# A graph layer in f32 on one core: setup and hooks reordered, and GpSimd in place of ScalarE issues two quadrants of adj

## The diff under test

In setup the copies of x come in eight parts, the later six issued by SyncE alone; ScalarE issues none of adj, which GpSimd does for quadrants 2 and 3, both first fills (between its squarings of x) and refills (a loop that waits for the slot to be multiplied). The quadrants of the two issuers have their own semaphores. The squares of u go to slot 5, a place for each step of a half (`u_squared`), so this slot is filled only after the last sum. The number stages, the early transposes (four in place of six) and the rows of L stand at other steps. In the loop `front(m)`, the lift and the projection of the even block and the load of x rows, comes ahead of the other hooks, the store moves from unit 16 to 20, and the load of x rows from 19 to 21.

```diff
-X_PARTS = 4
+X_PARTS = 8
+JUNK_SLOT = IN_SLOTS - 3
-QUADS_OF_ACT = (2, 3)
+QUADS_OF_POOL = (2, 3)
+X_OF_BOTH = 2
-TURNED_EARLY = 6
+TURNED_EARLY = 4
+TURNS_AT = 12
-PAIR_ACT = dict(lift=0, v_tanh=4, log=7, tanh=10, store=16)
+PAIR_ACT = dict(lift=0, v_tanh=4, log=7, tanh=10, store=20)
-EVEN_PE, EVEN_ACT, LOAD_X = 17, 16, 19
-LAST_ACT = dict(v_tanh=19, log=22, tanh=24, store=30)
+EVEN_PE, EVEN_ACT, LOAD_X = 17, 16, 21
+LAST_ACT = dict(v_tanh=21, log=23, tanh=25, store=31)
...
+        u_squared = a_in[JUNK_SLOT][:, :, :].rearrange("p g c -> p (g c)").rearrange("p (t d) -> p t d", d=D)
+        step_landed_pool = [sem(f"step_landed_pool_{i}") for i in range(IN_SLOTS)]
...
-                eng.dma_start(a_in[slot][R * q:R * (q + 1), :, :], adj_v[m, j, k, q]).then_inc(step_landed[slot], DMA)
+                landed = step_landed if q in QUADS_OF_SP else step_landed_pool
+                eng.dma_start(a_in[slot][R * q:R * (q + 1), :, :], adj_v[m, j, k, q]).then_inc(landed[slot], DMA)
...
-                hooks = list(hooks) + front(m)
+                hooks = front(m) + list(hooks)
...
         def _(sp):
             for n in range(X_PARTS):
-                load_x_part(sp, n, QUADS_OF_SP)
+                load_x_part(sp, n, range(QUADS) if n >= X_OF_BOTH else QUADS_OF_SP)
...
+                    if m == 0 and s == JUNK_SLOT:
+                        sp.wait_ge(u_reduced, PERIOD)
...
                 reduce_u(g)
-                if g >= PART_UNITS:
-                    at = g - PART_UNITS
-                    if at < len(early):
-                        early[at]()
-                    if at < TURNED_EARLY:
-                        turn(0, at)
-            L_rows(0)
-            L_rows(1)
+                run(zip((7, 7, 10, 11, 12, 15), early), g)
+                if 0 <= g - TURNS_AT < TURNED_EARLY:
+                    turn(0, g - TURNS_AT)
             first = []
+            for w in range(4):
+                L_rows(w)
...
-            def refills(m, n):
-                if n % 2 == 0:
-                    s = n // 2 - 1 + IN_SLOTS
-                    pair, s = m + s // PAIR_STEPS, s % PAIR_STEPS
-                    if pair < PAIRS and (pair, s) >= (0, IN_SLOTS):
-                        act.wait_ge(unit_multiplied, PAIR_UNITS * pair + 2 * (s - IN_SLOTS) + 2)
-                        load_adj(act, pair, s, QUADS_OF_ACT)
...
-                wait(act, u_reduced, g)
-                if g == 0:
-                    act.wait_ge(bias_done, 5)
-                a.activation(squared[:, :, :].rearrange("p (k t) f -> p k t f", k=2), u, ACT.Square)\
-                    .then_inc(u_taken, 1)
+                wait(act, u_reduced, g - PART_UNITS + 1)
+                a.activation(u_squared[:, first:first + UNIT_TILES, :].rearrange("p (k t) f -> p k t f", k=2), u,
+                             ACT.Square).then_inc(u_taken, 1)
...
-                if g < X_SLOTS[0]:
-                    load_adj(act, 0, g, QUADS_OF_ACT)
-                run(zip((10, 12, 14), early), g)
-            act.wait_ge(x_squared, PERIOD)
-            for s in range(*X_SLOTS):
-                load_adj(act, 0, s, QUADS_OF_ACT)
+                run(zip((10, 11, 15), early), g)
...
                 g_e.tensor_tensor(y[:, tiles, :], x_all[:, tiles, :], x_all[:, tiles, :], ALU.mult)\
                     .then_inc(x_squared, 1)
+                if g % 3 == 0 and g > 0:
+                    load_adj(pool, 0, g // 3 - 1, QUADS_OF_POOL)
+            for m in range(PAIRS):
+                for s in range(PAIR_STEPS):
+                    if (m, s) >= (0, JUNK_SLOT):
+                        if m == 0 and s == JUNK_SLOT:
+                            pool.wait_ge(u_reduced, PERIOD)
+                        if m == 0 and s == X_SLOTS[0]:
+                            pool.wait_ge(x_turned, PERIOD)
+                            pool.wait_ge(x_squared, PERIOD)
+                        wait(pool, unit_multiplied, PAIR_UNITS * m + 2 * (s - IN_SLOTS) + 2)
+                        load_adj(pool, m, s, QUADS_OF_POOL)
...
-            pe.wait_ge(embed_in, 2 * DMA)
-            pe.wait_ge(layer_in, 3 * DMA)
             pe.wait_ge(consts_set, 2)
```

More of the change, by code:

```diff
@@ L229, in _ @@
             for n in range(X_PARTS):
-                load_x_part(sp, n, QUADS_OF_SP)
+                load_x_part(sp, n, range(QUADS) if n >= X_OF_BOTH else QUADS_OF_SP)
             for m in range(PAIRS):
                 for s in range(PAIR_STEPS):
-                    slot = s % IN_SLOTS
+                    if m == 0 and s == JUNK_SLOT:
+                        sp.wait_ge(u_reduced, PERIOD)
                     if m == 0 and s == X_SLOTS[0]:
@@ L245, in turn @@
                 slot, at = place(n)
-                dve.wait_ge(step_landed[slot], QUADS * DMA * ((PAIR_STEPS * m + n // 2) // IN_SLOTS + 1))
+                uses = (PAIR_STEPS * m + n // 2) // IN_SLOTS + 1
+                dve.wait_ge(step_landed[slot], len(QUADS_OF_SP) * DMA * uses)
+                dve.wait_ge(step_landed_pool[slot], len(QUADS_OF_POOL) * DMA * uses)
                 unit = a_in[slot][:, :, at:at + UNIT_COLS]
@@ L321, in reduce_u @@
                 dve.wait_ge(u_taken, g + 1)
-                v.tensor_reduce(out=N.sq[:, N.n + first:N.n + first + UNIT_TILES], in_=squared[:, :, :], axis=AXIS.X,
-                                op=ALU.add).then_inc(u_reduced, 1)
+                v.tensor_reduce(out=N.sq[:, N.n + first:N.n + first + UNIT_TILES],
+                                in_=u_squared[:, first:first + UNIT_TILES, :], axis=AXIS.X, op=ALU.add)\
+                    .then_inc(u_reduced, 1)
             def L_rows(w):
@@ L483, in _ @@
                 reduce_u(g)
-                if g >= PART_UNITS:
-                    at = g - PART_UNITS
-                    if at < len(early):
-                        early[at]()
-                    if at < TURNED_EARLY:
-                        turn(0, at)
-            L_rows(0)
-            L_rows(1)
+                run(zip((7, 7, 10, 11, 12, 15), early), g)
+                if 0 <= g - TURNS_AT < TURNED_EARLY:
+                    turn(0, g - TURNS_AT)
             first = []
+            for w in range(4):
+                L_rows(w)
             for i, stage in enumerate(late):
-                first += [(TURNED_EARLY + i, stage), (TURNED_EARLY + i, lambda i=i: L_rows(2 + i))]
+                first.append((TURNED_EARLY + i, stage))
+            for i in range(4, PART_UNITS):
+                first.append((TURNED_EARLY + i - 4, lambda i=i: L_rows(i)))
             for i in range(PART_UNITS):
@@ L501, in _ @@
             a = nc.scalar
-            def refills(m, n):
-                if n % 2 == 0:
-                    s = n // 2 - 1 + IN_SLOTS
-                    pair, s = m + s // PAIR_STEPS, s % PAIR_STEPS
-                    if pair < PAIRS and (pair, s) >= (0, IN_SLOTS):
-                        act.wait_ge(unit_multiplied, PAIR_UNITS * pair + 2 * (s - IN_SLOTS) + 2)
-                        load_adj(act, pair, s, QUADS_OF_ACT)
             def blocks(m, hooks):
                 for n in range(PAIR_UNITS):
-                    refills(m, n)
                     run(hooks, n)
@@ L613, in _ @@
                 .then_inc(embed_in, DMA)
[L614 to L620, removed]
+            load_x_part(act, 0, QUADS_OF_POOL)
+            act.dma_start(w_x[:, 0:D], layer[0:P, :]).then_inc(layer_in, DMA)
+            act.dma_start(b_layer[:, :], layer_bias.rearrange("(a n) -> a n", a=1).to_broadcast([P, D]))\
+                .then_inc(layer_in, DMA)
+            act.dma_start(w_v[:, 0:D], layer[P:2 * P, :]).then_inc(layer_in, DMA)
+            for n in range(1, X_OF_BOTH):
+                load_x_part(act, n, QUADS_OF_POOL)
             early, late = number_stages(0), number_stages(1)
@@ L690, in project_all_x @@
                         if k == 0:
-                            pe.wait_ge(bias_done, 5)
+                            pe.wait_ge(embed_in, 2 * DMA)
+                            pe.wait_ge(bias_done, 2)
                         wait(pe, u_taken, k - 1)
@@ L696, in project_all_x @@
                         last.then_inc(u_made, 1)
+                        if k == 0:
+                            pe.wait_ge(layer_in, 3 * DMA)
+                            pe.wait_ge(bias_done, 5)
                         wait(pe, px_taken, k)
```

## The computation

```python
h = h_mul(x, embed)                      # exp_map_zero(log_map_zero(x) @ W)
h = h_add(h, embed_bias[None, :])
neigh = exp_map_zero(adj @ log_map_zero(h))
out = h_mul(jnp.concatenate((x, neigh), axis=1), layer)
out = h_add(out, layer_bias[None, :])
x = _layernorm(x + out, axis=-1)
```

## The kernel as it stood

| | before |
|---|---|
| median of 3 runs | 1096.88 us (1093.71 to 1099.27) |
| the profiled execution | 1093.22 us, its span 1091.4 us |
| first product with adj (L671) starts at | 94.65 us |
| last product with adj ends, ScalarE lifts the last block at | 1061.60 us |
| TensorE busy, 0 to 30, 30 to 60, 60 to 90 us | 11.16, 21.37, 17.89 us |
| TensorE busy, 400 to 1000 us | 581.9 of 600 us, granted clock 0.97 |
| DMA, 60 to 90 us; 400 to 1000 us | 73 GB/s; 285 GB/s |

### Its profile

The page is one execution under the profiler, slowest core; times in us unless marked ns, Lnnn a source line. Parts: engine busy times, 40 slices in busy tenths (PEclk is TensorE's granted clock), DMA queues, the critical chain, the costliest instruction groups (busy, mean ns, idle before and its releaser), DMA issues.

```text
span 1091.4 us, 7953 instructions
## 1 busy us (share of the span) xinstructions
PE 986.6 (90%) x2624; PEld 480.5 (44%) x2624; DVE 830.8 (76%) x1531; ACT 136.2 (12%) x314; POOL 16.9 (2%) x22
## 2 busy tenths in 40 slices
PE   3667999999799989999899989998999989998990
PEld 3563444544444444444444444443444444443440
DVE  2388999489964998299955999199946998299846
ACT  2465210010100110001000010011000010011111
POOL 4100000000000000000000000000000000000000
PEclk9886999999899989999899989999899989999895
DMA  9946999999999999999999999999999999999000
GB/s 252 339 81 134 263 317 301 335 278 295 258 301 294 273 290 271 304 271 298 251 302 291 276 284 288 305 261 308 260 301 292 279 268 303 306 252 318 12 10 10
DMA packets 297273, 281.89 MB, mean 258 GB/s; under 512 B 9872, under 2 KB 297232, under 8 KB 297232
## 3 DMA queue, kind: packets, MB, share of 16 engines
q10 hardware_dynamic: 157712, 145.05, 49.9%
q1 hardware_dynamic: 139520, 136.33, 47.9%
HBM read 277.15 MB, written 4.19 MB: 258 GB/s over the span
## 4 chain that ended last, share of the span: by engine, by line
PE 56%; DVE 33%; ACTq 5%; ACT 4%; issue 2%; DVEq 0%
PE psum L671 51%; DVE a_in L248 16%; PE psum L712 3%; ACTq L192 2%; ACT y L598 2%; DVE y L433 2%; DVE y L402 1%; DVE x_rows L428 1%; ACTq L603 1%; ACTq L197 1%; DVE v_numbers L441 1%; PE psum L713 1%; DVE pair_numbers L417 1%; DVE squared L416 1%; DVE pair_numbers L265 1%
## 5 line engine op out<-in xcount | busy, mean ns | idle before, releaser
L671 PE MATMUL psum<-a_in,L 128*128 128x512 f32 x2048 | 899.0, 601 | 5.6 <-DVE L L330 5.6
L671 PEld LDWEIGHTS psum<-a_in,L 128*128 128x128 f32 x2048 | 394.5, 193 | 497.9 <-issue 484.1
L248 DVE STREAM_TRANSPOSE a_in<-a_in 128x2048 f32<-128x2048 f32 x256 | 573.7, 2286 | 24.2 <-DMA a_in<-adj 22.0
L385 DVE COPY v_numbers<-psum 128x8 f32<-128x8 f32 (+1 forms) x9 | 1.5, 165 | 156.9 <-PE psum L713 156.9
L712 PE MATMUL psum<-w_v,lifted 128*128 128x129 f32 x128 | 36.4, 379 | 33.9 <-ACT lifted L572 33.9
L571 ACT ACTIVATE lifted<-psum 128x512 f32<-128x512 f32 x16 | 9.6, 597 | 419.5 <-issue 406.4
L598 ACT ACTIVATE y<-y,v_numbers 128x128 f32<-128x128 f32 x64 | 25.6, 480 | 190.1 <-DVE v_numbers L456 190.1
L712 PEld LDWEIGHTS psum<-w_v,lifted 128*128 128x128 f32 x128 | 25.7, 243 | 44.3 <-ACT lifted L572 40.5
L694 PE MATMUL psum<-w_embed,lifted 128*128 128x129 f32 x128 | 21.8, 323 | 18.1 <-ACT lifted L520 18.1
L322 DVE TENSOR_REDUCE L_numbers<-squared 128x4 f32<-128x512 f32 x16 | 10.7, 670 | 27.5 <-ACT squared L533 27.5
L699 PE MATMUL psum<-w_x,lifted 128*128 128x129 f32 x128 | 22.9, 336 | 7.5 <-ACT x_dot L541 7.5
(11 more groups left out here) (183 smaller groups left out, 308.9 us busy)
## 6 DMA issues: line engine op xcount, KB each, us to landing
a_in<-adj SPq DMA_DIRECT2D x256, 512.0 KB, 8.5
a_in<-adj ACTq DMA_DIRECT2D x256, 512.0 KB, 9.9
x_rows<-x ACTq DMA_DIRECT2D x32, 128.0 KB, 8.1
out<-y ACTq DMA_DIRECT2D x28, 128.0 KB, 8.0
x_all<-x SPq DMA_DIRECT2D x16, 128.0 KB, 6.5
x_all<-x ACTq DMA_DIRECT2D x16, 128.0 KB, 7.5
out<-y ACTq DMA_DIRECT2D x8, 64.0 KB, 1.8
w_embed<-embed ACTq DMA_DIRECT2D x1, 64.0 KB, 2.7
```

The lines of the kernel that those rows point to most:

```text
L248: v.transpose(unit, unit).then_inc(unit_turned, 1)
L671: last = t_e.matmul(bank, L[:, UNIT_TILES * w + i, :], a_in[slot][:, :, at + R * i:at + R * (i + 1)], start=w == 0 and i == 0, stop=w == P ...
```

## Expected

Setup, then TensorE hardly waiting for adj, were taken to bound the kernel. 1097 - 30 (setup) + 4 (turned units) - 33 (lift) - 5 (clock) + 4 (loads) = 1037 us, between 1012 and 1100.

## Timing with the edit

The edit cost 15.9% of the run time.

| | before | changed |
|---|---|---|
| median | 1096.28 us (4 runs) | 1269.53 us (4 runs, 1267.86 to 1275.63) |
| ratio | 1 | 1.1589 (95% interval 1.1541 to 1.1638) |
| profiled execution, its span | 1093.22, 1091.4 us | 1267.86, 1265.4 us |
| first product with adj starts | 94.65 us | 78.84 us |
| ScalarE lifts the last block at | 1061.60 us | 1234.16 us |

The account below looks back on a forecast made before the run.

Parts of the forecast that it names:

- The step that failed: Loop: the loads of adj run a few per cent faster, some 286 GB/s averaged over a pair; 4 us allowed.
- The way named to the other side: Loop: GpSimd issues longer than about 3.6 us set the pace; at 4.5 us, kernel about 1240 us; slower given 0.17.
- Setup: Before the first product with adj: ScalarE freed of adj issues, TensorE begins near 65 instead of 94.65 us, 30 us gained.
- The hooks: Loop, even block's projection: with the lift ahead of the store, almost all 33 us of waiting for it go.
- The clock's share: Loop: the clock, which sagged after the gaps of the even projection's wait, returns perhaps 5 us more.

## Review

### Why the prediction was wrong

**The main cause.** The loop of the changed kernel is bound by how fast adj comes in, since the change replaced one of two hardware queues by GpSimd's software queue. With refills of half of adj issued by GpSimd the loop ran at 235 GB/s in place of 285, VectorE waited 348 us for adj in place of 22, and the kernel took 1269.5 us. With only those refills given back to ScalarE, and all else of the change kept, it took 1026.4 us; with only those refills moved to GpSimd, and nothing else, 1266.4 us. So this part costs 243 us with the reordering and 173 without it (1266.4 against 1093.5), and it is the whole of the slowdown.

**How it acts.** A queue alone carries 200 to 215 GB/s: 199 in the changed kernel while only SyncE's is filled, 214 with all of adj by SyncE (1338.0 us), 213 to 216 with all by GpSimd (1352.4 us). The two hardware queues of the kernel before carried 337 GB/s in a stretch where both were filled. SyncE's and GpSimd's carry about 250, and unevenly: 197 for GpSimd's, 50 for SyncE's. A step needs 1.05 MB of each. As an estimate from these rates, GpSimd's takes 1.05 MB / 197 GB/s = 5.3 us, in which SyncE's moves 0.27 MB; the remaining 0.78 MB go alone at 199 GB/s in 3.9 us. Together 9.2 us a step, where 9.03 us were measured and TensorE needs 7.0 us. The two phases aren't that clean in the trace: GpSimd's queue was empty in only 115 of 600 us, and for another 160 us it moved 20 to 150 GB/s. Nor is the empty time the whole loss: with one quadrant by SyncE and three by GpSimd the queues were filled practically throughout, and the loop still ran at 232 GB/s (1290.9 us).

The changed kernel's row of this pace, with granted clock and GB/s in the last columns but one:

```profile
400.00:1000.00 600.00, 500.88 (x1162) 219.75 (x1160) 383.62 (x620) 35.68 (x70) 84.15 (x130) 0.92 1.08 235
```

**What the limit belongs to** stays open in part. It is not just the number of hardware queues. With quadrants 2 and 3 by GpSimd, 0 by SyncE and 1 by ScalarE (1186.0 us), the two hardware queues carried only 205 GB/s together, 102 each, while both were filled and GpSimd's was empty. They wrote to the same half of the partitions there (0 to 63), and to different halves in the stretch with 337 GB/s. A limit of about 215 GB/s for each half fits all of these, but no run was made to test it. It doesn't by itself say why SyncE's and GpSimd's queues, which also write to different halves, carry only about 250: there SyncE's gets a quarter of GpSimd's rate.

**The step that failed** was that the loads would keep up: it asked for some 286 GB/s, held that to be within reach because two slices of the kernel before showed 335 and 339 GB/s, and allowed 4 us for it. The pair of queues gave 235 GB/s, and this term cost 243 us, by far more than all that the rest gained. Those slices were measured with SyncE's and ScalarE's queues feeding the loads. The prediction carried their rate over to a pair of queues that no row had shown, as if the rate belonged to the transfer engines alone. The trace before had a hint, a stretch with one queue filled at 208 GB/s.

**The way named to the other side** was right about GpSimd and wrong about the mechanism. It said that an issue by GpSimd longer than 3.6 us would set the pace. An issue took 0.65 us, and GpSimd waited 930 us for slots. The 1240 us that it gave was near the measured time by chance.

**Setup** was to start the products at 65 us and did so at 78.8, 16 us gained in place of 30. The last copies of x landed 24.2 us after their issue, beside GpSimd's first fills. With all of adj by SyncE, its first fills behind the copies of x, they took at most 9.1 us and the products began at 64.8 us. That kernel changes the order of the fills as well as the issuer, so which of the two delays x isn't separated.

**The hooks**, with the lift of the even block ahead of the store, did what was forecast. The wait of the even projection for its lift fell from 33.9 to 3.4 us, and to 2.6 us with the refills back on ScalarE. The clock's share was put too small: with the refills back on ScalarE the granted clock in the loop was 1.00 (0.97 before), and the products with adj fell from 899 to 885 us and the projections (both of their products) from 58 to 46 us, 26 us in place of 5. That kernel took 1026.4 us, 67 us less than before; in the changed kernel this gain is hidden behind the transfers.

**Of the Trainium skill**, two sections bear on this. "DMA: Bandwidth & Descriptors", section "SWDGE vs HWDGE vs iDMA", says that inside each transfer engine the software and the hardware path feed different queues and the engine round-robins between them. The changed kernel agrees for most of the time in which both queues are filled: packets of 4096 against 1024 bytes, and rates of 197 against 50 GB/s. It doesn't in 63 of the 600 us looked at, nor does the kernel with three quadrants by GpSimd in 159 of 600 us, at about ten to one. The same page of the Trainium skill, section "Issuing engines are not separate DMA queues", says that issuing from several engines only saves issue time. The runs agree where the two hardware queues write to the same half of the partitions (205 GB/s, beside 214 from one). They differ where the two write to different halves: 337 GB/s, with the same 512 KB transfers.

### What to carry to other kernels

Before moving transfers to another issuer, ask which queues will carry them then, what that pair has been shown to carry together and into which partitions, and whether the kernel needs that rate; here 285 GB/s were needed and the new pair gave 235. Judge a queue by GB/s, by the time to landing and by who waits for whom, and not by the DMA share, which read 1.08 at both rates. When a change has several parts and one makes transfers the limit, the gains of the others don't show in its time, so time the parts alone: here the reordering, with the first fills of two quadrants by GpSimd, was worth 6% by itself.

### What the runs showed of the hardware

- One queue, hardware or software, with packets of 1 or 4 KB, carried 199 to 216 GB/s in these kernels, whose transfers of 512 KB each fill 32 partitions.
- Two hardware queues carried 337 GB/s in a stretch where they wrote to different halves of the partitions, and 205 GB/s where both wrote to partitions 0 to 63.
- GpSimd's software queue beside SyncE's hardware queue took the larger part: 512 KB landed in 11.0 against 20.5 us with equal shares, and in 15.3 against 44.8 us when GpSimd had three quarters. The rates were about four to one most of the time and about ten to one at times; why stays open.
- GpSimd's issue of 512 pieces of 1 KB took 0.65 us (0.82 us at most), with VectorE busy for 66% of the span.
- A slow queue held its issuing engine: ScalarE stood 33 us over six issues of 512 KB, with GpSimd's queue filled for most of them, and TensorE waited 126.6 us for the lifts behind them.
